# A graph network's adjacency build and aggregations: shared compares from a table of near keys, and the last block taken chunk by chunk

## What was changed

Adjacency: the destination one-hots of a window's three tiles are made by one compare of two tensors (a table of column numbers, each four times, against a table that holds for every tile the keys of it and the next three), and lie interleaved in memory; ScalarE makes that table of near keys for each destination block, two blocks deep, and the lowering of the keys on VectorE is gone. The inner loop takes four tiles a pass in two halves, each with its own release, and TensorE waits for each tile alone. Layers: the last block of each aggregation takes the chunks outside and the nodes inside, so that a chunk is finished after 50 products; its chunks are stored one by one, and the first two groups are loaded back while the aggregation still runs, into other places of the work area. The dummy products between aggregation and weights are gone.

```diff
-THIRD, THIRD_BITS = 171, 9
-assert all(n * THIRD >> THIRD_BITS == n // GT for n in range(ET))
+KEYS = 4
+MORE = 4
+MORE_BITS = 2
+XT = ET_USED + 8
+assert GT <= KEYS and MORE == 1 << MORE_BITS
...
-BUSY_BEFORE_GEMM = (31, 31, 46)
...
-        src_hots = area((RING + 1) * GT * 196).bitcast(F16).rearrange("p (r g c) -> p r g c", r=RING + 1, g=GT)
-        dst_hots = area((RING + 1) * GT * P // 2).bitcast(F16).rearrange("p (r g c) -> p r g c", r=RING + 1, g=GT)
+        src_hots = area(RING * GT * 196).bitcast(F16).rearrange("p (r g c) -> p r g c", r=RING, g=GT)
+        dst_hots = area(RING * KEYS * P // 2).bitcast(F16).rearrange("p (r c g) -> p r c g", r=RING, g=KEYS)
+        src_more = area(MORE * 196).bitcast(F16).rearrange("p (g c) -> p g c", g=MORE)
+        dst_more = area(MORE * P // 2).bitcast(F16).rearrange("p (h c i) -> p h c i", h=2, i=MORE // 2)
+        iota_keys = area(WPT * P * KEYS // 2).bitcast(F16).rearrange("p (c g) -> p c g", g=KEYS)
+        near_keys = area(2 * XT * KEYS // 2).bitcast(F16).rearrange("p (b t g) -> p b t g", b=2, g=KEYS)
...
-            then(dve.tensor_scalar(n_f, n_f, 1.0, float(GT - 1), ALU.max, ALU.add))
-            then(dve.tensor_scalar(n_i, n_f, float(THIRD), None, ALU.mult))
-            dve.tensor_scalar(ranges[:, 0:NW, 0], n_i, THIRD_BITS, None,
+            then(dve.tensor_scalar(n_i, n_f, float(GT), float(2 * MORE - GT - 1), ALU.max, ALU.add))
+            dve.tensor_scalar(ranges[:, 0:NW, 0], n_i, MORE_BITS, None,
                               ALU.logical_shift_right).then_inc(ranges_set, 1)
...
+            def wide(hots, t):
+
+                return dve.tensor_scalar(hots[:, 0:SC], iota_row[:, 0:SC], low_of[:, bass.ds(t, 1)], None, ALU.is_equal)
+
+            def narrow(hots, b, q, t, count):
+
+                return dve.tensor_tensor(hots, iota_keys[:, q * P:(q + 1) * P, 0:count],
+                                         near_keys[:, b, bass.ds(t, 1), 0:count].to_broadcast([P, P, count]),
+                                         ALU.is_equal)
+
+            def load_ranges(d, b):
+                dve.load(range_regs[b], ranges[0:1, bass.ds(d * WPT, WPT), :].rearrange("p w r -> p (w r)"))
 
             def statistics(d):
                 dve.wait_ge(x_in, d * 16 + 16)
                 dve.bn_stats(stats[:, bass.ds(d, 1), :].rearrange("p a s -> p (a s)"), x_tile).then_inc(stats_set, 1)
 
-            def lower_keys(d):
-                dve.wait_ge(hots_ready, d * WPT + 1)
-                dve.wait_ge(more_ready, dve.snap(more, min_val=0, max_val=NW * (ET // GT + 1)) + 1)
-
-                dve.tensor_scalar(key_of[:, 0:ET_USED], key_of[:, 0:ET_USED], -float(WPT * P), None,
-                                  ALU.add).then_inc(based, 1)
-
-            def block(d, q, n, lo):
-                n = dve.snap(n, min_val=1, max_val=ET // GT + 1)
-                first = dve.snap(lo, min_val=0, max_val=ET - GT)
+            def block(d, b, q):
+                n = dve.snap(range_regs[b][2 * q], min_val=1, max_val=XT // MORE + 1)
+                first = dve.snap(range_regs[b][2 * q + 1], min_val=0, max_val=XT - KEYS)
+                if q == 0:
+                    dve.wait_ge(keys_near, d + 1)
                 dve.wait_ge(win_ready, d * WPT + (q + 1))
-                hots(q % RING, q, first, None if q else d + 1).then_inc(hots_ready, 1)
+                narrow(dst_hots[:, q % RING, :, :], b, q, first, KEYS)
+                for g in range(GT):
+                    last = wide(src_hots[:, q % RING, g, :], first + g)
+                last.then_inc(hots_ready, 1)
                 with dve.If(n > 1):
-                    dve.reg_mov(tile, lo)
+                    dve.reg_add(tile, range_regs[b][2 * q + 1], GT)
                     with dve.Fori(1, n):
-                        dve.reg_add(tile, tile, GT)
-                        c = dve.snap(more, min_val=0, max_val=NW * (ET // GT + 1))
-                        dve.wait_ge(more_free, c + 1)
-                        hots(RING, q, dve.snap(tile, min_val=GT, max_val=ET - GT)).then_inc(more_ready, 1)
+                        c = dve.snap(more, min_val=0, max_val=NW * (XT // MORE + 1))
+                        at = dve.snap(tile, min_val=GT, max_val=XT - MORE)
+                        for half in range(2):
+                            dve.wait_ge(more_free[half], c + 1)
+                            narrow(dst_more[:, half, :, :], b, q, at + 2 * half, MORE // 2)
+                            for g in (2 * half, 2 * half + 1):
+                                wide(src_more[:, g, :], at + g).then_inc(more_ready[g], 1)
+                        dve.reg_add(tile, tile, MORE)
                         dve.reg_add(more, more, 1)
 
-            dve.sem_inc(more_ready, 1)
-            dve.sem_inc(hots_ready, 1)
-            dve.load(range_regs, ranges[0:1, 0:WPT, :].rearrange("p w r -> p (w r)"))
-            with dve.Fori(0, NT) as d:
-                lower_keys(d)
-                for q in range(WPT - 1):
-                    block(d, q, range_regs[2 * q], range_regs[2 * q + 1])
-                dve.reg_mov(last_n, range_regs[2 * WPT - 2])
-                dve.reg_mov(last_lo, range_regs[2 * WPT - 1])
-                statistics(d)
-                load_ranges(d + 1)
-                block(d, WPT - 1, last_n, last_lo)
+            def destinations(d, b, last):
+                for q in range(WPT):
+                    if q == WPT - 1:
+                        statistics(d)
+                        if not last:
+                            load_ranges(d + 1, 1 - b)
+                    block(d, b, q)
+
+            load_ranges(0, 0)
+            with dve.Fori(0, NT // 2) as pair:
+                for b in range(2):
+                    destinations(pair * 2 + b, b, False)
+            destinations(NT - 1, 0, True)
...
+            def bring_keys_near(d):
+
+                act.activation(near_keys[:, d % 2, :, :],
+                               bass.AP(key_of.tensor, key_of.offset, [key_of.ap[0], [1, XT], [1, KEYS]]),
+                               ACT.Identity, bias=key_base[:, d:d + 1]).then_inc(keys_near, 1)
+
+            act.wait_ge(consts_set, 10)
+            act.wait_ge(ranges_set, 2)
+            bring_keys_near(0)
+            bring_keys_near(1)
             for w in range(NW):
+                d = w // WPT
+                if w % WPT == 2 and 1 <= d < NT - 1:
+                    act.wait_ge(hots_ready, d * WPT + 1)
+                    bring_keys_near(d + 1)
...
             def window(d, q, n):
                 if not (isinstance(d, int) and d * WPT + q < WBUF):
                     pe.wait_ge(win_out, d * WPT + (q - WBUF + 1))
-                pe.wait_ge(hots_ready, d * WPT + (q + 2))
+                pe.wait_ge(hots_ready, d * WPT + (q + 1))
                 for g in range(GT - 1):
-                    add(q, q % RING, g, g == 0, False)
+                    add_static(q, g)
                 with pe.If(n > 1):
                     with pe.Fori(1, n):
-                        c = pe.snap(more, min_val=0, max_val=NW * (ET // GT + 1))
-                        pe.wait_ge(more_ready, c + 2)
-                        for g in range(GT):
-                            mm = add(q, RING, g, False, False)
-                        mm.then_inc(more_free, 1)
+                        c = pe.snap(more, min_val=0, max_val=NW * (XT // MORE + 1))
+                        for g in range(MORE):
+                            pe.wait_ge(more_ready[g], c + 1)
+                            mm = add(q, dst_more[:, g // 2, :, g % 2], src_more[:, g, :], False, False)
+                            if g % 2:
+                                mm.then_inc(more_free[g // 2], 1)
                         pe.reg_add(more, more, 1)
-                add(q, q % RING, GT - 1, False, True).then_inc(win_ready, 1)
+                add_static(q, GT - 1).then_inc(win_ready, 1)
...
-        agg_in = [work[:, a:a + 4 * GN].rearrange("p (k n) -> p k n", k=4) for a in range(5632, 5632 + 3 * 4 * GN, 4 * GN)]
-        y_ring = work[:, 9728:9728 + 2 * H].rearrange("p (r n) -> p r n", r=2)
-        h_ring = work[:, 9728 + 2 * H:9728 + 5 * H].rearrange("p (r n) -> p r n", r=3)
+        agg_in = [work[:, a:a + 4 * GN].rearrange("p (k n) -> p k n", k=4) for a in (13312, 10624, 11648)]
+        h_ring = work[:, 6656:6656 + 3 * H].rearrange("p (r n) -> p r n", r=3)
+        y_ring = work[:, 6656 + 3 * H:6656 + 5 * H].rearrange("p (r n) -> p r n", r=2)
+        pad_rows = work[:, 13312:13312 + H]
+        agg_in_behind = (0, 10624 + 4 * GN - 9600, N)
...
-                        if j == k - 1 and c == CH // 2:
+                        if j == k - 1 and c == 0:
                             load_aggregates(0)
+                        if j == k - 1 and c == 4:
+                            load_aggregates(1)
...
+                sp.wait_ge(agg_ready, CH * first[layer + 1])
                 for g in range(NG + 3):
                     if layer == 2 and g >= SAVE_LAG:
```

(129 more changed lines are left out.)

## What the kernel has to compute

```python
def _gcn_conv(x, W, b, row, col, norm, n_nodes):
    h = x @ W
    msg = h[col] * norm[:, None]
    out = jax.ops.segment_sum(msg, row, num_segments=n_nodes)
    return out + b
...
h = jax.nn.relu(_gcn_conv(x, W1, b1, row, col, norm, n))     # 256 -> 512
h = jax.nn.relu(_gcn_conv(h, W2, b2, row, col, norm, n))     # 512 -> 512
h = jax.nn.relu(_gcn_conv(h, W3, b3, row, col, norm, n))     # 512 -> 512
return h @ Wfc + bfc
...
x = x + _L0_gnn_ref(_layernorm(x, axis=-1), edge_index, ...)
x = x + _L0_ffn_ref(_layernorm(x, axis=-1)[None], ...)[0]
```

## Where the time went without the edit

| | us |
|---|---|
| median of three runs | 1617.32 (1616.44 to 1617.43) |
| the profiled execution's own time | 1615.96 |
| span of its profile | 1614.1 |
| TensorE busy | 1411.5 (87%) |
| VectorE busy | 743.6 (46%) |
| ScalarE busy | 374.5 (23%) |
| GpSimd busy | 196.9 (12%) |

### One profiled run, no edit

One profiled execution on the slowest core, in us unless ns is written; L12 is line 12 of the kernel. 1 busy time (PEld: TensorE's weight loads), 2 busy tenths in 40 slices (PEclk: granted clock), 3 DMA queues, 4 the chain that ended last, 5 costly groups with the idle time before them and its releaser, 6 DMA issues. The chain is left out here.

```text
span 1614.1 us, 27134 instructions
## 1 busy us (share of the span) xinstructions
PE 1411.5 (87%) x7937; PEld 899.6 (56%) x7938; DVE 743.6 (46%) x2434; ACT 374.5 (23%) x659; POOL 196.9 (12%) x231
## 2 busy tenths in 40 slices
PE   1566667676899999999999999999999999699996
PEld 0112333333555675555556875555557887589896
DVE  5689999898500271101001430101002777467774
ACT  0012333333100251101001420100002333164452
POOL 1000000000000130000001410000002332324341
PEclk9977776777899999999999999999999999699998
DMA  0011233233301372101113731200206542234441
GB/s 13 10 39 45 76 80 82 79 83 80 84 32 28 94 215 93 63 18 40 37 36 105 202 99 74 81 5 34 72 1 217 180 142 79 72 123 149 139 153 42
DMA packets 131561, 132.99 MB, mean 82 GB/s; under 512 B 11782, under 2 KB 123490, under 8 KB 130347
## 3 DMA queue, kind: packets, MB, share of 16 engines
q1 hardware_dynamic: 127403, 123.65, 25.4%
q0 software_dynamic: 4096, 8.56, 1.7%
HBM read 69.05 MB, written 46.57 MB: 72 GB/s over the span
## 5 line engine op out<-in xcount | busy, mean ns | idle before, releaser
L1051 PE MATMUL banks<-AT,work 128*128 (+2 forms) x3220 | 615.0, 352 | 0.0
L1051 PEld LDWEIGHTS banks<-AT,work 128*128 (+1 forms) x3220 | 312.9, 97 | 300.5
L467 PE MATMUL win_ps<-work 128*128 128x391 f16 x747 | 230.9, 450 | 144.8 <-DVE work L375 105.3
L371 DVE TENSOR_SCALAR work<-work 128x391 f16<-128x391 f16 x747 | 237.2, 317 | 44.8 <-PE win_ps L467 42.5
L759 DVE TENSOR_SCALAR work<-banks,scale 128x446 f32<-128x446 f32 x30 | 20.5, 683 | 508.1 <-PE banks L1057 506.5
L467 PEld LDWEIGHTS win_ps<-work 128*128 128x128 f16 x747 | 64.9, 113 | 228.1 <-DVE work L375 138.4
L375 DVE TENSOR_SCALAR work<-work 128x128 f16<-128x128 f16 x747 | 188.3, 252 | 0.3 <-issue 0.2
L443 ACT ACTIVATE work<-win_ps 128x391 f16<-128x391 f32 x200 | 99.7, 498 | 300.2 <-PE win_ps L467 299.0
L731 POOL TENSOR_TENSOR agg_lo<-work,agg_hi 128x512 fp32r<-128x512 f32 (+3 forms) x75 | 80.9, 1081 | 554.3 <-ACT agg_hi L898 554.3
L883 ACT ACTIVATE work<-banks,scale 128x447 f32<-128x447 f32 (+1 forms) x40 | 25.3, 634 | 528.3 <-PE banks L1057 524.5
L1076 PE MATMUL banks<-w_hi,agg_hi 128*128 128x512 f32 (+1 forms) x250 | 100.8, 403 | 3.3 <-POOL agg_lo L731 3.2
(11 more groups left out here) (206 smaller groups left out, 1592.9 us busy)
## 6 DMA issues: line engine op xcount, KB each, us to landing
AT<-work SPq DMA_DIRECT2D x200, 97.8 KB, 3.2
AT<-in_L_ffn_w SPq DMA_DIRECT2D x16, 1024.0 KB, 5.7
h_dram<-work SPq DMA_DIRECT2D x48, 256.0 KB, 2.5
work<-agg_dram SPq DMA_DIRECT2D x24, 512.0 KB, 4.6
agg_dram<-work SPq DMA_DIRECT2D x40, 223.0 KB, 3.3
work<-h_dram SPq DMA_DIRECT2D x8, 1088.0 KB
agg_dram<-work SPq DMA_DIRECT2D x30, 223.5 KB, 4.3
rows_dram<-AT SPq DMA_DIRECT2D x24, 256.0 KB
```

Of the source, the lines that this page charges most:

```text
L371: dve.tensor_scalar(src_hots[:, ring, g, 0:SC], iota_row[:, 0:SC], low_of[:, bass.ds(first + g, 1)], None, ALU.is_equal)
L467: return pe.matmul(win_ps[:, q % WBUF, 0:SC], dst_hots[:, ring, g, :], src_hots[:, ring, g, 0:SC], start=first, stop=last, skip_group_chec ...
L1051: pe.matmul(banks[:, c, 0:CS[c + 1] - CS[c]], parts[n % 2][:, part, bass.ds(d, 1), :].rearrange("p a f -> p (a f)"), AT[:, bass.ds(d, 1), ...
```

## Measured

Change in run time: -1.1%.

The changed kernel takes 1598.26 us, the median of four runs (1596.38 to 1599.97), against 1616.88 us before; the ratio is 0.9885, with a 95% interval from 0.9873 to 0.9897. It is faster by 19 us where 71 were forecast, and lies above the range. The profiled span is 1594.5 us.

What follows compares the result with a forecast made beforehand. VectorE was taken to bound the adjacency stage, and the hand-over from aggregation to weights the layers. Terms of -24, -35, -12 and about -26 us, less 20 for TensorE and 6 for loading, gave about -71: 1546 us, between 1518 and 1592.

Steps and rivals of the forecast that it cites:

- allowance for TensorE: Adjacency stage: TensorE, at a reduced clock and two thirds busy, lies close behind VectorE and takes back perhaps 20 of 71 us.
- the hand-over between each aggregation and its weights: Layers: dummy products and the wait behind them fall away, about -26 us, of which the third node group gives back some 6.
- the sum: Whole kernel: the adjacency and layer gains, less what TensorE takes back, come to about -71 us, giving 1546 us.
- the case for a slower kernel: Adjacency: quarter-rate compare (+28 us) and doubled one-hot loads (0.11 us more per tile), about 1640 us; slower by over 0.2%: chance 0.06.
- One compare of 512 results: VectorE, adjacency: replaces three narrow compares, likeliest 0.39 us in place of 0.51; 0.12 us for each of 200 windows, -24 us.
- 45 passes: Adjacency inner loop: some 45 four-tile passes of about 1.46 us replace 49; 66 us in place of 101, -35.
- hardly wait: Adjacency inner loop: the new passes hardly wait for TensorE, where 42.5 us of waiting stood before; part of the -35 us.
- Lowering the keys: VectorE, adjacency: its some 0.5 us in each of 25 blocks falls away, -12 us; ScalarE has room for the table.
- The third layer's 11.6 us of dummy products and waiting: Third layer, between aggregation and weights: these 11.6 us fall away, part of about -26 us over the layers.

## Review

### Why the prediction was wrong

The forecast was 1546 us: 51 us from the adjacency stage, after an allowance for TensorE, and 20 from the hand-over between each aggregation and its weights. The kernel took 1598.26 us, 18.6 less than before.

**The main cause: the two-block loop on VectorE does not keep its own code.** The change needs a table of near keys two deep, and the simple way to choose the side is to unroll VectorE's loop by two. Each of its 12 iterations then fetches its instructions anew: the instruction queue moves 77 packets from 60 to 400 us in place of 7. At each of the 11 jumps back VectorE stands still, 2.9 and 3.5 us at the first two and 4.05 to 5.03 us at the rest, together 45 of the 50.0 us of waiting that no engine released. With the loop over single blocks and everything else of the change kept, the kernel took 1545.94 us, 52 us less than the changed kernel; with the blocks written out, 1535.97 us; and the old kernel with nothing but its loop made two blocks long took 1665.59 us, in one run, against 1617.05. So the loop's length alone costs some 50 us, in the old kernel as in the new one. The Trainium skill states such a rule in "Runtime: NRT & Kernel Launch", under "Instruction fetch mechanics": code is fetched ahead in order, and a taken branch to a target outside the small window held makes the engine wait for a fetch. The traces agree, with 2.9 to 5.0 us at the jump and no wait of over 0.5 us at issue in the straight code.

**Step by step.**

- The step that failed: the sum took VectorE's time for a block from rows of a loop of one block and carried it into a loop of two. The stall was in no row of the kernel before, where the stage moves 7 instruction packets, and in no term, neither in the sum nor in the case for a slower kernel. That case spoke of a slow compare and of slow weight loads; neither came (0.34 us a compare, 119 ns a load in place of 113).
- Compares. One compare of 512 results was put at 0.39 us and a window of three tiles at 1.08 us in place of 1.20; measured are 0.34 from its start to the next and 1.03. This step held; over 200 windows the measured 0.17 us each come to 34 us, where 24 were forecast.
- The inner loop and the allowance for TensorE. 45 passes were expected, 44 ran. They were to hardly wait, and 20 of 71 us were set aside for TensorE. VectorE's waits for TensorE, which were 42.5 us ahead of the wide compares, are 27.7 us ahead of the narrow ones, and 15.6 us without the stall; so "hardly wait" was too much said, and the allowance about covers it. Lowering the keys fell away as foreseen.
- A second term that the sum lacked: the new table of column numbers. GpSimd takes 8.67 us to write it, a VectorE operation beside it takes 8.82 us in place of 0.47, and VectorE's loop starts 8.2 us later. No run took this out.
- The stage as a whole. With the loop over single blocks the aggregations start at 358.4 us in place of 414.6: 56 us won, where 51 were forecast. From the loop's first operation on it is 64 us; 8 are lost ahead of it.
- The layers gave 15.5 us in place of 20. From the first aggregation matmul to the weights it is 8.9 us in the first layer (132.7 in place of 141.5), 8.2 in the second and 2.6 in the third; 4 us come back elsewhere, most of them behind the third layer's weights. The third layer's 11.6 us of dummy products and waiting was to fall away; 9.28 us of waiting stayed. GpSimd had its two memsets, which wait for the whole aggregation, ahead of its first subtraction, which makes the low parts that the weights wait for. Between the memsets and that subtraction 7.30 us pass that the profile puts down to no engine; the dummy products had covered both. With the memsets moved behind, the subtraction starts while the aggregation still runs, and the kernel took 1591.31 us in place of 1598.26. No row shows what fills the 7.30 us. The Trainium skill's "GPSIMD Engine Reference", under "Instruction dispatch", tells of a load of about 6 us at the first call of a freshly loaded kernel, with no instruction in the profile to show for it. The 7.30 us here, and 6.28 us ahead of the reduction over partitions that ends the first layer, are longer, but of that size.
- The dummy products had also kept the clock. Behind them, from 1234.4 to 1238 us in the kernel before, the granted clock is 1.00; behind the third layer's wait in the changed one the matmuls take 0.63 us at half the granted clock, of its two levels 1.2 and 2.4 GHz the lower, in place of 0.39, for about 3.5 us.

With the stall taken out, the total comes out: 56 us from the stage and 14 from the layers, 1545.94 us measured against 1546. That it meets the forecast so closely is luck: the 8 us lost ahead of the loop and the 6 missing in the layers are made up within the loop, where the compares alone gave 10 us more than was put down.

**What stays open.** How much code VectorE keeps was not measured: a loop of one block is not fetched anew, with the old compares as with the new (7 and 8 packets from 60 to 400 us), and one of two blocks is, with either (66 and 77). Nor is it shown what fills a stop of 4.60 us in which one packet of 1.02 us comes. Why the written-out blocks are 10 us faster than the loop of single blocks was not tried; VectorE's small waits that no engine releases are 1.5 us in them and 9.4 in the loop, which would be most of it.

### What to carry to other kernels

Unrolling a loop changes more than its instructions: when the body grows, look in the new trace at the packets of the instruction queue and at the waits that nothing released. If they recur once an iteration, make the body shorter, by choosing the buffer with a register, or write the loop out, so that code is only fetched forward. And before a filler or a covering wait is taken out, look for what it covered on every engine, also on those that were waiting at the time.

### What was not expected of the hardware

- A jump back to code that has to be fetched stops VectorE for 2.9 to 5.0 us in the changed kernel, and for 2.8 to 3.1 in the old one with its loop made two blocks long. At the stop of 4.60 us one packet comes, of 1.02 us, and VectorE goes on 2.4 us after its end. Code used in order, 49 packets of 8 KB from 60 to 400 us, brings no wait at issue of over 0.5 us.
- GpSimd needs 7.30 us from its last memset to its first subtraction, when its last operation before the memsets was the reduction over partitions that ends the second layer. With the subtraction ahead of the memsets nothing of this is seen: it starts at 1185.04 us, after 255.75 us of waiting for ScalarE, as soon as ScalarE's part is there. So whatever fills the 7.30 us can pass while GpSimd waits at the subtraction itself, and does not while it waits at an earlier instruction.
- While GpSimd writes 4096 column numbers to a partition (8.67 us), a VectorE operation that started beside it takes 8.82 us in place of 0.47.
